# A decoder's last stage as jobs in the slots of its second layer's attentions, where it was a loop behind them

## The chip, the cores and the metric

One core of a Trainium2 chip. The metric is the device time of one execution in microseconds, the median of the runs shown; all data is float32.

## The reference, cut to what matters

Eight batches of 128 tokens of width 128 go through two layers. Each step is `x = layernorm(x + f(x))`:

```python
x = ln(x + L0_attn(x)); x = ln(x + L0_xattn(x, ctx)); x = ln(x + L0_ffn(x))   # ffn: 8 experts, top 1, capacity 160
x = ln(x + L1_attn(x)); x = ln(x + L1_xattn(x, ctx)); x = ln(x + L1_ffn(x))

def L1_ffn(x):                                  # per token; 16 experts of width 64, top 2, and a shared one
    shared = silu(x @ ws_gate) * (x @ ws_up) @ ws_down
    scores = sigmoid(x @ gate_w.T)
    w, idx = top_k(scores, 2); w = w / (w.sum(-1) + 1e-20) * 2.5
    route = zeros(T, 16).at[rows, idx].set(w)
    g, u = x @ w_gate[e], x @ w_up[e]           # all 16 experts, for every token
    return sum_e(route[:, e] * ((silu(g) * u) @ w_down[e])) + shared
```

The second layer's attentions have 16 heads: the own one 8 wide (its softmax weights are summed to one factor for each token's own values), the cross one 64 wide over 77 context tokens and a null key. The cross attention's input and output go through a norm that first divides by the row's maximum. Only L1_ffn is computed at another place after the change.

## The kernel before, in words

The work of a layer is cut into **units** of four heads of one batch: 32 units "a" of own attention and 32 "x" of cross attention. `unit_slots` (L111) lays them in one order, in the second layer ten a-units, then x and a in turn, then the last ten x-units alone (from slot 54 on); slot n is the one whose unit is scored there. In slot n PE computes the scores of unit n into one of two score banks, turns the probabilities of unit n-3 and multiplies those of unit n-4 by the values. VectorE takes the maximum of unit n (L917), then sums of unit n-1 (L930, L938); ScalarE makes the four exponentials of unit n (L782) and copies turned probabilities out (L789); POOL scales the probabilities of x-units (L1318).

Everything else is a **job**: projections and turns (`qa`, `ka`, `va`, `xa`, `xx`, `ta`, `ya`, `yx`) laid by hand in slots by `plan` (L162). The jobs of the whole kernel form one sequence and take two PSUM banks in turn, `job_ps[index % 2]`; job j waits on PE until job j-2 is emptied by its engine ("s" for ScalarE, "v" for VectorE). All engines walk the same slots in order: units first, then the slot's jobs, then (VectorE) its `stats`; POOL takes scalings, then its own list. There is no other scheduling: an instruction that waits holds all that stand behind it on its engine.

For batch k of the second layer the cross attention's product `yx` is copied to y_x (L1019), then VectorE makes the statistic `sz`, POOL `after_x` (norm by row maximum, gain, residual), VectorE `sx`, POOL `norm_x` and, for another batch, `take` (the copy of the next tile, two or more batches on, into cur_a, L1304), which PE turns as job `xa` (L582). y_x of batch k stands in slot 21, 29, 37, 45, 53, 60, 64 and 68.

Behind the last slot each engine enters its own loop for the last stage (`pe_ffn`, `act_ffn`, `dve_ffn`, `gp_ffn`), pipelined over two batches: PE turns a tile, computes gates, shared products (L430) and four products 512 wide, in four banks of their own (the score and flip banks); ScalarE takes tanh of two of them (L893), VectorE makes `(tanh + 1) * g` (L1197) and `* u` (L1204) between the small steps of the top-2 choice (L1208 to L1244); POOL scales by the route (L1426); PE turns the result in the value banks (L753) and multiplies down; VectorE adds the residual and takes statistics, POOL norms, SyncE stores 64 KB.

## Time and profile before

| | us |
|---|---|
| median of 3 runs (625.97 to 639.98) | 625.99 |
| the profiled execution, its own time | 629.73 |
| its span, first to last instruction | 627.9 |
| busy: PE 537.3, VectorE (DVE) 308.4, ScalarE (ACT) 287.5, POOL 206.6 | |
| mean granted clock of PE | 0.881 |

Times in the rows are from the span's start. Two PE rows (one matmul each for high and low part) make one float32 product; ends of PE rows are modelled and overlap, so starts are the surer figures. A granted clock of 1.00 is 2.4 GHz, 0.50 is 1.2 GHz. The second layer runs from 340 to about 546 us, the loop of the last stage from there to the end. "idle before <- X" is the engine's idle time ahead of a row and who ended it.

### The profile page before, as it was taken

Reading aid. Unit: us, or ns where it says so; the run is one execution under the profiler, and the core shown is the slowest. Engines: PE = TensorE matmul, PEld = TensorE weight load, DVE = VectorE, ACT = ScalarE, POOL = GpSimd, SP = SyncE. Lnnn points to the kernel's source line nnn. Section 1 sums busy time; section 2 is a strip of 40 time slices with the busy share of each in tenths; the row PEclk is TensorE's granted clock in tenths of the full one; section 3 lists DMA queues with packets and bytes.
Section 4 is the critical chain, followed back from the end, with each engine's and each line's share of the span. In section 5 each row is a group of like instructions: output and inputs, shape, how many; then the busy total and the mean of one; then the engine's idle time right before and its main releaser. Section 6 shows DMA issues by size and latency. Waiting matters only on the chain. (4 is left out here: it accounts for less than half of the span.)

```text
span 627.9 us, 10338 instructions
## 1 busy us (share of the span) xinstructions
PE 537.3 (86%) x3348; PEld 386.9 (62%) x3348; DVE 308.4 (49%) x881; ACT 287.5 (46%) x939; POOL 206.6 (33%) x384
## 2 busy tenths in 40 slices
PE   4999889999999999889832877989889868789994
PEld 4866555777778776454832766668667636547663
DVE  1333334645645666230215463665555743168882
ACT  2545445666666643236200453665565754223330
POOL 2000011323313443032016013463563674434443
PEclk9699999999999999979985665797697987889997
DMA  8900000000000000002541000000000000000000
GB/s 317 336 2 0 1 2 0 3 1 1 1 2 1 1 2 2 1 9 68 154 139 25 0 2 0 2 1 2 1 2 1 2 1 1 0 1 9 7 5 13
DMA packets 12208, 17.53 MB, mean 28 GB/s; under 512 B 897, under 2 KB 9729, under 8 KB 11777
## 3 DMA queue, kind: packets, MB, share of 16 engines
q1 hardware_dynamic: 11650, 15.89, 7.5%
q0 software_dynamic: 512, 1.05, 0.6%
q8 instruction: 26, 0.43, 0.3%
q14 instruction: 20, 0.16, 0.1%
HBM read 14.58 MB, written 2.36 MB: 27 GB/s over the span
## 5 line engine op out<-in xcount | busy, mean ns | idle before, releaser
L782 ACT ACTIVATE probs<-bank,negmax 128x128 f32<-128x128 f32 (+2 forms) x512 | 135.4, 351 | 69.9 <-DVE negmax L917 69.1
L917 DVE TENSOR_REDUCE negmax<-bank 128x4 f32<-128x512 f32 (+2 forms) x128 | 73.8, 577 | 93.6 <-PE bank L430 93.2
L1318 POOL TENSOR_TENSOR probs<-probs,xinv 128x308 f32<-128x308 f32 (+1 forms) x64 | 44.9, 704 | 126.2 <-DVE xinv L933 125.8
L430 PE MATMUL bank<-k_a,q_a 40*128 40x128 f32 (+1 forms) x512 | 82.9, 313 | 3.3 <-ACT probs L782 2.3
L430 PEld LDWEIGHTS bank<-k_a,q_a 40*128 40x128 f32 (+1 forms) x512 | 70.2, 213 | 17.6 <-issue 9.9
L430 PE MATMUL bank<-xt_a,attn_sb 128*128 128x128 f32 x384 | 65.0, 329 | 6.0 <-DMA attn_sb<-attn 3.7
L496 PE MATMUL bank<-const_sb,probs 128*128 128x128 f32 (+2 forms) x384 | 64.2, 293 | 4.1 <-POOL probs L1318 4.0
L430 PEld LDWEIGHTS bank<-xt_a,attn_sb 128*128 128x128 f32 x384 | 59.1, 237 | 11.7 <-issue 5.7
L789 ACT COPY probs_t<-bank 128x512 f32<-128x512 f32 (+1 forms) x64 | 37.6, 587 | 53.4 <-PE bank L496 53.4
L496 PEld LDWEIGHTS bank<-const_sb,probs 128*128 128x128 f32 (+2 forms) x384 | 44.7, 141 | 21.3 <-POOL probs L1318 6.1
L430 PE MATMUL bank<-g_x,xt_x 128*128 128x308 f32 (+1 forms) x128 | 52.6, 497 | 3.2 <-ACT xt_x L819 1.7
L430 PE MATMUL bank<-probs_t,v_x 77*64 77x128 f32 (+1 forms) x512 | 47.1, 310 | 2.8 <-ACT mixt_x L797 1.9
L430 PE MATMUL bank<-ctx_all,ffn_sb 128*128 128x308 f32 x128 | 44.2, 462 | 4.2 <-ACT k_a L828 1.7
L430 PEld LDWEIGHTS bank<-probs_t,v_x 77*64 77x64 f32 (+1 forms) x512 | 30.1, 150 | 24.5 <-issue 19.5
L828 ACT ACTIVATE k_a<-bank,kb_scaled 128x128 f32<-128x128 f32 x96 | 27.4, 369 | 25.0 <-PE bank L430 24.3
L430 PE MATMUL bank<-cross_sb,mixt_x 128*128 128x128 f32 x256 | 35.3, 295 | 2.1 <-ACT mixt_x L797 2.1
L430 PE MATMUL bank<-ffn_sb,xt_a 128*128 128x512 f32 (+2 forms) x96 | 35.8, 524 | 1.1 <-ACT xt_a L884 1.1
L430 PEld LDWEIGHTS bank<-cross_sb,mixt_x 128*128 128x128 f32 x256 | 32.4, 206 | 6.0 <-issue 5.8
L1281 POOL TENSOR_TENSOR rstd<-ve,minus_half 128x1 f32<-128x1 f32 x56 | 31.8, 568 | 10.3 <-POOL ve L1280 10.3
L430 PEld LDWEIGHTS bank<-ctx_all,ffn_sb 128*128 128x128 f32 x128 | 21.1, 194 | 22.2 <-ACT g_x L560 7.8
L430 PE MATMUL bank<-cross_sb,ctx_all 128*77 128x512 f32 x64 | 32.8, 649 | 1.3 <-ACT k_a L828 1.1
L560 ACT ACTIVATE g_x<-bank 128x308 f32<-128x308 f32 x40 | 17.2, 431 | 30.7 <-PE bank L430 30.0
(184 smaller groups left out, 752.6 us busy)
## 6 DMA issues: line engine op xcount, KB each, us to landing
cross_sb<-cross SPq DMA_DIRECT2D x2, 2113.5 KB, 14.5
w_sb<-w SPq DMA_DIRECT2D x16, 256.0 KB, 4.9
ffn_sb<-ffn SPq DMA_DIRECT2D x1, 1672.0 KB, 8.1
attn_sb<-attn SPq DMA_DIRECT2D x2, 512.0 KB, 6.1
attn_sb<-attn SPq DMA_DIRECT2D x1, 772.0 KB, 19.1
slots_dram<-hidden SPq DMA_DIRECT2D x1, 640.0 KB, 19.3
outs_dram<-slot_out SPq DMA_DIRECT2D x2, 320.0 KB, 4.3
out<-cur_x SPq DMA_DIRECT2D x8, 64.0 KB, 1.5
```

What stands on the lines that cost most here:

```text
L430: return nc.tensor.matmul(out_ap, lhs, rhs, start=first, stop=last)
L496: last = nc.tensor.transpose(flip_ps[u.turn % 2][0:keys, i * P:(i + 1) * P], probs[:, u.ring, i, 0:keys], ident)
L560: return nc.scalar.mul(to, part, X_SCALE)
L782: last = nc.scalar.activation(probs[:, u.ring, i, 0:keys], scores[:, i, :], ACT.Exp, bias=negmax[:, u.par, i:i + 1])
L789: nc.scalar.copy(probs_t[0:keys, turned, :, :], flip_ps[turned][0:keys, :].rearrange("p (h t) -> p h t", h=GROUP))\
L828: last = nc.scalar.activation(k_a[:, first + i, :], ps[:, i * P:(i + 1) * P], ACT.Identity, scale=cfg["scale"], bias=kb_scaled[:, 4 * n + ...
L917: nc.vector.tensor_reduce(negmax[:, u.par, :], scores_of(layer, u), axis=AX_X, op=ALU.max, negate=True)\
L1281: step(gp.tensor_tensor(rstd[:], ve[:], minus_half[:], ALU.pow))
L1318: gp.tensor_tensor(part, part, xinv[:, u.ring, :].unsqueeze(2).to_broadcast([P, GROUP, keys_of(layer, u)]), ALU.mult)\
```

## The change

The four loops are gone. `plan_ffn` lays the last stage of batch k as eleven jobs, four steps of `stats` and two entries for POOL into slots 5 to 16 after the slot of `yx`. For slot s = slot of yx + 5: ft (turn) s, fgate s+1, best s+2, without s+3, fg0 fu0 and second s+4, fg1 fu1 and route s+5, fs s+6, routes (POOL) s+7, fh0 fh1 s+8, fd s+10, norm_f (POOL) s+11. So batch 0 stands in slots 26 to 37, 3 in 50 to 61, 4 in 58 to 69, 5 in 65 to 76, 6 in 69 to 80, 7 in 73 to 84; there are 90 slots instead of 74. Within a slot a list keeps the order in which `plan` put its entries: those of earlier batches first. The products now use the two job banks, where they had eight banks. y_f, out_sb and two xt_f tiles lie in slot_out, which is free by then, as xt_a, y_a and cur_x are in use; PE turns the tile straight from xres, so that POOL's copy falls away. The loads and the eight stores stay, the stores unrolled. The routing steps are the same operations, in four groups with a wait before each dependent one.

```diff
@@ -156,7 +156,26 @@
 
     if name[0] in "mg" or (name[0] == "v" and name != "va"):
         return "sv"[at % 2]
-    return "v" if name[0:2] in ("qa", "va", "ba", "ya", "yx", "nk") else "s"
+    return "v" if name[0:2] in ("qa", "va", "ba", "ya", "yx", "nk", "fg", "fu", "fd") else "s"
+
+
+def plan_ffn(put, jobs, stats, pool, at, k):
+
+    put(jobs, at, "ft", k)
+    put(jobs, at + 1, "fgate", k)
+    put(stats, at + 2, "best", k)
+    put(stats, at + 3, "without", k)
+    put(stats, at + 4, "second", k)
+    for c in range(2):
+        put(jobs, at + 4 + c, f"fg{c}", k)
+        put(jobs, at + 4 + c, f"fu{c}", k)
+    put(stats, at + 5, "route", k)
+    put(jobs, at + 6, "fs", k)
+    put(pool, at + 7, "routes", k)
+    for c in range(2):
+        put(jobs, at + 8, f"fh{c}", k)
+    put(jobs, at + 10, "fd", k)
+    put(pool, at + 11, "norm_f", k)
 
 
 def plan(layer):
...
@@ -203,9 +222,9 @@
         put(pool, end + 1, "after_x", k)
         if layer:
             put(stats, end, "sz", k)
-            if k < BATCHES - 1:
-                put(stats, end + 2, "sx", k)
-                put(pool, end + 3, "norm_x", k)
+            put(stats, end + 2, "sx", k)
+            put(pool, end + 3, "norm_x", k)
+            plan_ffn(put, jobs, stats, pool, end + 5, k)
     return jobs, stats, pool
...
@@ -376,7 +395,8 @@
         outs_dram = nc.dram_tensor("outs_dram", (SLOTS, D), F32).ap()
 
 
-        xt_f, y_f, out_sb = xt_a, y["a"], cur_x
+        xt_f, y_f, out_sb = slot_out[:, 0:2, :], slot_out[:, 2, :], slot_out[:, 3, :]
+        bns_f, mv_f = sb("bns_f", [P, 6]), sb("mv_f", [P, 2])
         gate_sb = sb("gate_sb", [P, E2 + 2 * M2])
 
         tanh_g = w1_sb[:, 0:2, :]
...
@@ -564,6 +582,38 @@
+
+        def pe_ffn_job(pe, s, ps, name, k):
+            wg, wu, wd = (cut(ffn_sb, F_COLS, n) for n in ("wg", "wu", "wd"))
+            xt, c = xt_f[:, k % 2, :], int(name[2]) if name[2:].isdigit() else 0
+            if name == "ft":
+                pe.wait_ge(s["normed_x"], k + 1)
+                return nc.tensor.transpose(ps[:, 0:P], xres[:, k, :], ident)
+            if name == "fgate":
+                if k == 0:
+                    pe.wait_ge(in_ffn, 16)
+                done(pe, 1, "ft", k)
+                mm(ps[:, 0:E2], xt, cut(ffn_sb, F_COLS, "gate"))
+                return mm(ps[:, E2:E2 + 2 * M2], xt, cut(ffn_sb, F_COLS, "ws"))
+            if name[0:2] == "fg":
+                return mm(ps[:, :], xt, wg[:, c * BANK:(c + 1) * BANK])
+            if name[0:2] == "fu":
+                return mm(ps[:, :], xt, wu[:, c * BANK:(c + 1) * BANK])
+            if name == "fs":
+                pe.wait_ge(f["hid_s"], k + 1)
+                return nc.tensor.transpose(ps[0:M2, 0:P], hid_s2[:], ident)
+            if name[0:2] == "fh":
+                pe.wait_ge(f["routed"], k * 2 + (1 + c))
+                for i in range(4):
+                    last = nc.tensor.transpose(ps[:, i * P:(i + 1) * P], hid_r[:, c, i * P:(i + 1) * P], ident)
+                return last
+            done(pe, 1, "fs", k)
+            mm(ps[:, 0:D], ht_s[:], wd[0:M2, 8 * D:9 * D], True, False)
+            for c in range(2):
+                done(pe, 1, f"fh{c}", k)
+                for i in range(4 * c, 4 * c + 4):
+                    last = mm(ps[:, 0:D], ht[:, i, :], wd[:, i * D:(i + 1) * D], False, i == 7)
+            return last
...
@@ -804,12 +802,28 @@
+        def act_squash(act, k):
+
+            done(act, 1, "fgate", k)
+            nc.scalar.activation(r16["exp"][:], gate_sb[:, 0:E2], ACT.Exp, scale=-1.0).then_inc(f["exp"], 1)
+            nc.scalar.activation(tanh_s[:], gate_sb[:, E2:E2 + M2], ACT.Tanh, scale=0.5).then_inc(f["tanh_s"], 1)
+
+            if name[0:2] == "fg" and name != "fgate":
+                act.wait_ge(job, j.index + 1)
+                nc.scalar.activation(tanh_g[:, int(name[2]), :], ps[:, :], ACT.Tanh, scale=0.5).then_inc(f["tanh"], 1)
+            if name == "ft":
+                last = nc.scalar.copy(xt_f[:, j.batch % 2, :], ps[:, 0:P])
+            elif name == "fs":
+                last = nc.scalar.copy(ht_s[:], ps[0:M2, 0:P])
+            elif name[0:2] == "fh":
+                c = int(name[2])
+                last = nc.scalar.copy(ht[:, 4 * c:4 * c + 4, :], ps[:, :].rearrange("p (n t) -> p n t", n=4))
...
@@ -836,6 +850,9 @@
                     act_unit_flip_out(act, layer, s, slot.flipped)
                 if slot.scored:
                     act_unit_exp(act, layer, s, slot.scored)
+                for name, k in slot.stats:
+                    if name == "best":
+                        act_squash(act, k)
                 for j in slot.jobs:
                     act_job(act, layer, s, j)
...
@@ -977,9 +960,90 @@
+        N_ROUTE = 13
+
+        def dve_route(dve, name, k):
+
+            rev = cut(const_sb, C_COLS, "rev16")
+
+            def after_step(n):
+                dve.wait_ge(f["chain"], k * N_ROUTE + n)
+
+            if name == "best":
+                dve.wait_ge(f["exp"], k + 1)
+                nc.vector.tensor_scalar(r16["sum"][:], r16["exp"][:], 1.0, None, ALU.add).then_inc(f["chain"], 1)
+                dve.wait_ge(f["tanh_s"], k + 1)
+                nc.vector.scalar_tensor_tensor(hid_s[:], tanh_s[:], 1.0, gate_sb[:, E2:E2 + M2], ALU.add, ALU.mult).then_inc(f["w"], 1)
+                after_step(1)
+                nc.vector.reciprocal(r16["score"][:], r16["sum"][:]).then_inc(f["chain"], 1)
+                dve.wait_ge(f["w"], k * 2 + 1)
+                if k > 0:
+                    dve.wait_ge(job, OF_NAME[1, "fs", k - 1].index + 1)
+                nc.vector.scalar_tensor_tensor(hid_s2[:], hid_s[:], 0.5, gate_sb[:, E2 + M2:], ALU.mult, ALU.mult)\
+                    .then_inc(f["hid_s"], 1)
+                after_step(2)
+                nc.vector.tensor_reduce(r1["m1"][:], r16["score"][:], axis=AX_X, op=ALU.max).then_inc(f["chain"], 1)
+            elif name == "without":
+                after_step(3)
+                nc.vector.scalar_tensor_tensor(r16["w1"][:], r16["score"][:], r1["m1"][:], rev, ALU.is_equal, ALU.mult).then_inc(f["chain"], 1)
+                after_step(4)
+                nc.vector.tensor_reduce(r1["x1"][:], r16["w1"][:], axis=AX_X, op=ALU.max).then_inc(f["chain"], 1)
+                after_step(5)
+                nc.vector.tensor_scalar(r16["one1"][:], r16["w1"][:], r1["x1"][:], None, ALU.is_equal).then_inc(f["chain"], 1)
+                after_step(6)
+                nc.vector.scalar_tensor_tensor(r16["rest"][:], r16["one1"][:], -4.0, r16["score"][:], ALU.mult, ALU.add).then_inc(f["chain"], 1)
+            elif name == "second":
+                after_step(7)
+                nc.vector.tensor_reduce(r1["m2"][:], r16["rest"][:], axis=AX_X, op=ALU.max).then_inc(f["chain"], 1)
+                after_step(8)
+                nc.vector.scalar_tensor_tensor(r16["w2"][:], r16["rest"][:], r1["m2"][:], rev, ALU.is_equal, ALU.mult).then_inc(f["chain"], 1)
+                nc.vector.tensor_scalar(r1["sum"][:], r1["m1"][:], r1["m2"][:], 1e-20, ALU.add, ALU.add).then_inc(f["chain"], 1)
+                after_step(10)
+                nc.vector.tensor_reduce(r1["x2"][:], r16["w2"][:], axis=AX_X, op=ALU.max).then_inc(f["chain"], 1)
+                nc.vector.reciprocal(r1["inv"][:], r1["sum"][:]).then_inc(f["chain"], 1)
+            else:
+                after_step(12)
+                nc.vector.tensor_scalar(r16["two"][:], r16["w2"][:], r1["x2"][:], r1["m2"][:], ALU.is_equal, ALU.mult).then_inc(f["chain"], 1)
+                after_step(13)
+                nc.vector.scalar_tensor_tensor(r16["sum"][:], r16["one1"][:], r1["m1"][:], r16["two"][:], ALU.mult, ALU.add)\
+                    .then_inc(f["w"], 1)
+                dve.wait_ge(f["w"], k * 2 + 2)
+                if k > 0:
+                    dve.wait_ge(f["routed"], k * 2)
+                nc.vector.tensor_scalar(r16["route"][:], r16["sum"][:], r1["inv"][:], 0.5 * ROUTE_SCALE, ALU.mult, ALU.mult)\
+                    .then_inc(f["route"], 1)
+
+        def dve_ffn_job(dve, j, ps):
+            name, k = j.name, j.batch
+            if name == "fgate":
+                nc.vector.tensor_copy(gate_sb[:], ps[:, 0:E2 + 2 * M2]).then_inc(evicted["v"], 1)
+            elif name[0:2] == "fg":
+                c = int(name[2])
+                dve.wait_ge(f["tanh"], k * 2 + (1 + c))
+                nc.vector.scalar_tensor_tensor(tanh_g[:, c, :], tanh_g[:, c, :], 1.0, ps[:, :], ALU.add, ALU.mult)\
+                    .then_inc(evicted["v"], 1)
+            elif name[0:2] == "fu":
+                c = int(name[2])
+                done(dve, 1, f"fg{c}", k)
+                if k > 0:
+                    dve.wait_ge(f["routed"], k * 2 - (1 - c))
+                nc.vector.tensor_tensor(hid[:, c, :], tanh_g[:, c, :], ps[:, :], ALU.mult).then_inc(evicted["v"], 1)
+            else:
+                if k > 0:
+                    dve.wait_ge(f["normed"], k)
+                nc.vector.tensor_tensor(y_f, ps[:, 0:D], tile_of(k), ALU.add).then_inc(evicted["v"], 1)
+                wait_done(dve, j)
+                nc.vector.bn_stats(bns_f[:], y_f).then_inc(f["st"], 1)
+                hold(dve, f["st"], k + 1)
+                nc.vector.bn_aggr(mv_f[:], bns_f[:]).then_inc(f["mv"], 1)
...
+            if name[0] == "f":
+                dve.wait_ge(job, j.index + 1)
+                dve_ffn_job(dve, j, ps)
...
@@ -1363,6 +1323,27 @@
+        def gp_routes(gp, k):
+
+            hold(gp, f["route"], k + 1)
+            n = BANK // M2
+            for c in range(2):
+                if k > 0:
+                    hold(gp, job, OF_NAME[1, f"fh{c}", k - 1].index + 1)
+                gp_done(gp, 1, f"fu{c}", k)
+                gp.tensor_tensor(hid_r[:, c, :].rearrange("p (e m) -> p e m", e=n), hid[:, c, :].rearrange("p (e m) -> p e m", e=n),
+                                 r16["route"][:, c * n:(c + 1) * n].unsqueeze(2).to_broadcast([P, n, M2]), ALU.mult)\
+                    .then_inc(f["routed"], 1)
+
+        def gp_norm_f(gp, k):
+
+            hold(gp, f["mv"], k + 1)
+            step = steps_of(gp, f["gp"], k, 2)
+            gp_scale(gp, step, mv_f[:, 1:2])
+            if k > 0:
+                hold(gp, f["out"], k * 16)
+            gp.tensor_scalar(out_sb, y_f, mv_f[:, 0:1], rstd[:], ALU.subtract, ALU.mult).then_inc(f["normed"], 1)
```

Left out of the diff are the removed lines: `pe_ffn`, `act_ffn`, `dve_ffn`, `gp_ffn` and `gp_ffn_take`, the last of which was called in the layer's slots for batches 0 and 1, and the lines that now dispatch to the new functions.

## Rows read from the trace of the kernel before

**Rows 1.** the page's busy tenths in 40 slices of 15.7 us: PE busy, and its granted clock.

```profile
PE   4999889999999999889832877989889868789994
...
PEclk9699999999999999979985665797697987889997
```

**Rows 2.** stretches: busy us (count) of PE, PEld, DVE, ACT, POOL; clock; DMA.

```profile
436.00:459.50 23.50, 21.44 (x129) 16.05 (x128) 13.40 (x40) 13.20 (x47) 12.10 (x25) 0.78 0.00 0
...
483.20:500.00 16.80, 14.67 (x112) 10.78 (x111) 12.47 (x38) 11.91 (x42) 11.45 (x23) 1.00 0.01 1
...
500.00:523.50 23.50, 17.78 (x96) 11.57 (x95) 10.48 (x37) 10.99 (x40) 12.71 (x25) 0.78 0.00 1
...
523.50:537.40 13.90, 11.49 (x73) 8.34 (x73) 5.08 (x18) 6.06 (x20) 7.33 (x14) 0.75 0.00 1
...
537.40:627.90 90.50, 73.73 (x369) 48.11 (x366) 59.24 (x214) 24.72 (x70) 40.30 (x68) 0.91 0.02 6
```

**Rows 3.** the same view, of short stretches of the layer and of the loop.

```profile
445.00:455.00 10.00, 10.00 (x44) 7.23 (x45) 5.02 (x14) 4.31 (x18) 4.23 (x9) 0.51 0.00 0
...
465.00:468.50 3.50, 1.86 (x13) 1.24 (x12) 2.77 (x8) 2.04 (x9) 2.89 (x6) 1.00 0.00 0
...
567.40:599.90 32.50, 32.42 (x166) 21.00 (x164) 28.47 (x102) 10.61 (x32) 15.74 (x25) 1.00 0.03 8
...
489.00:492.40 3.40, 2.37 (x19) 1.52 (x19) 3.05 (x9) 2.50 (x11) 2.66 (x5) 1.00 0.01 2
```

**Rows 4.** order of time (start us, duration us, engine, line), a rhythm's chain.

```profile
459.49 0.29 DVE L1019 COPY y_x<-bank 128x128 f32<-128x128 f32 x1 [1.31 <-PE bank L585]
...
468.64 0.45 PE L582 MATMUL bank<-const_sb,cur_a 128*128 128x128 f32 x1 [0.45 <-POOL cur_a L1304]
```

**Rows 5.** the same view, r_sum of VectorE and routes of POOL.

```profile
549.10 0.17 DVE L1208 TENSOR_SCALAR r_sum<-r_exp 128x16 f32<-128x16 f32 x1 [0.28 <-ACT r_exp L889]
...
575.01 2.04 POOL L1426 TENSOR_TENSOR w_sb<-w_sb,r_route 128x512 f32<-128x512 f32 x2 [3.74 <-DVE r_route L1244]
...
576.31 0.77 DVE L1208 TENSOR_SCALAR r_sum<-r_exp 128x16 f32<-128x16 f32 x1 [0.28 <-ACT r_exp L889]
...
584.36 0.79 DVE L1208 TENSOR_SCALAR r_sum<-r_exp 128x16 f32<-128x16 f32 x1 [0.28 <-ACT r_exp L889]
```

**Rows 6.** order of time, PE in one turn of the loop.

```profile
577.08 1.04 PE L753 MATMUL bank<-const_sb,w_sb 128*128 128x128 f32 x8
...
578.50 2.05 PE L430 MATMUL bank<-ffn_sb,w_sb 128*128 128x128 f32 x16
...
580.39 4.05 PE L430 MATMUL bank<-ffn_sb,xt_a 128*128 128x16 f32 x12
```

**Rows 7.** groups over three loops (count, busy us, mean ns, idle before).

```profile
L1197 DVE SCALAR_TENSOR_TENSOR w_sb<-w_sb,bank 128x512 f32<-128x512 f32 x6 | 4.1, 686 | 0.0
...
L893 ACT ACTIVATE w_sb<-bank 128x512 f32<-128x512 f32 x6 | 3.3, 584 | 0.2 <-PE bank L430 0.2
```

**Rows 8.** the same view, maxima and exponentials in one rhythm.

```profile
L917 DVE TENSOR_REDUCE negmax<-bank 128x4 f32<-128x512 f32 x4 | 2.7, 686 | 4.0 <-PE bank L430 4.0
...
L782 ACT ACTIVATE probs<-bank,negmax 128x128 f32<-128x128 f32 x16 | 4.6, 373 | 0.4 <-DVE negmax L917 0.4
```

**Rows 9.** order of time, places from slot 53 to the end.

```profile
500.01 0.29 DVE L1019 COPY y_x<-bank 128x128 f32<-128x128 f32 x1 [1.27 <-PE bank L585]
...
516.12 0.31 PE L585 MATMUL bank<-const_sb,cur_x 128*128 128x128 f32 x1 [2.30 <-POOL cur_x L1294]
...
537.53 0.29 DVE L1019 COPY y_x<-bank 128x128 f32<-128x128 f32 x1 [4.23 <-PE bank L430]
...
546.04 0.29 DVE L1019 COPY y_x<-bank 128x128 f32<-128x128 f32 x1 [2.24 <-POOL xres L1286]
...
607.95 0.31 DVE L1170 COPY gate_sb<-bank 128x144 f32<-128x144 f32 x1 [0.20 <-issue]
...
619.04 3.49 PE L430 MATMUL bank<-ffn_sb,w_sb 128*128 128x128 f32 x16
```

235 lines of the change are left out of this document (17 added, 218 removed).

## The prediction

> **What bounds the kernel now.** The busy tenths by slice show one engine high nearly everywhere, PE, and its granted clock low in slices 22 to 36, which are the second layer and the start of the last stage [rows 1]. The windows, cut where VectorE copies a batch's cross-attention product (y_x), show the second layer in its rhythm: some 23.6 us for a batch (the rhythm behind the one shown is alike, 23.7), PE busy 21.4 of them at a mean clock of 0.78, VectorE 13.4, ScalarE 13.2, POOL 12.1 [rows 2]. Behind the layer stand 90.5 us with the products of all eight batches [rows 2]. So the work moves from a stretch where PE and VectorE are both nearly full to one where only PE is, and PE only because it runs slowly.
>
> The clock: in every rhythm PE has one thin stretch (busy 1.86 of 3.5 us), and then runs at 1.2 GHz for some ten microseconds, full to the brim (10.00 of 10.00) [rows 3]. At 2.4 GHz those ten would be about five; a batch of the layer is thus 21.4 - 5.1 = 16.3 us of PE. The thin stretch is the chain that decides the rhythm: y_x copied at 459.49, normed twice by POOL with a VectorE statistic between, taken into cur_a, and turned by PE at 468.64, 9.15 us later [rows 4].
>
> The last stage's loop has a period of 8.06 us (two VectorE steps of neighbouring batches at 576.31 and 584.36) [rows 5]; PE is busy all of it at full clock, VectorE 28.47 of 32.50 [rows 3].
>
> **What the change moves.** Per batch PE gets a turn (0.3), the gates and the four wide products (4.05 in one merged row), turn of the shared half (0.3), eight turns of the routed half (1.04 merged) and the down products (about 2.05 plus 0.3 for the shared one) [rows 6]; less the overlaps of their ends, 7.7 us. VectorE gets two pairs of 0.69 us passes and some twenty small steps, 28.47 / 4.03 loops = 7.1 us [rows 3, 7]. ScalarE gets two passes of 0.58, two copies of as much, four small ones: 3.4 [rows 7]. POOL gets the two passes of routes (2.04) and the last norm, some 1.7: 3.7, less nothing that stood in the layer [rows 5]. The stores are the same eight from SyncE's queue, behind which nothing stands. The unrolling takes loop branches away, of which I count nothing: no row shows one on the path.
>
> Walking the new lists, batch k's products start five slots behind its y_x: 0 to 3 stand wholly among attentions, 4 ends in slot 68, 5, 6 and 7 start in slots 65, 69 and 73, with no attention left but the drain of the last units. Now by stretches.
>
> *Up to y_x of batch 1 (436.1).* Only ft, the gates, best and without of batch 0: some 2 us of VectorE before its y_x statistics. **+2** (0 to 4).
>
> *Two full rhythms, slots 29 to 45.* Floor: PE 16.3 + 7.7 = 24.0 at full clock. VectorE comes to 13.4 + 7.1 = 20.5, POOL 12.1 + 3.7 = 15.8, ScalarE 16.6, so PE alone could set 24. But every queue is in order and all products share two banks. I walked one rhythm, from y_x's end, with the durations of the rows [rows 6 to 8] (a max is 0.69 or, for the cross units, some 0.5; four exponentials 1.0 to 1.1). VectorE copies y_x, does the four steps of "without" (1.0, ahead of the y_x statistic in the list), the statistic (until 2.35), the max of slot 30, row sums and weights of a finished group (1.5); ScalarE's exponentials end at 3.8 and its tanh of fg0 at 4.4; VectorE frees the first bank at 5.1. PE had run xx, scores, values, fg0 and fu0 by 3.05 and stands until 5.15 for va's bank: 2.1 idle. In slot 31 the tanh stands behind four exponentials behind a 0.69 max behind "second": banks free at 10.35 and 11.1, two stops of 0.6. The y_x statistic sx is listed after fg1, fu1 and route, so it ends at 12.6 (before, about 6.5 after the copy); norm and take follow to 15.1, and the turn of the next tile at 15.15 instead of 9.15. PE idles 1.9 there. Then routes (2.04) stand in POOL behind the take, so fh0 and fh1 wait, 0.8, and flips, mixed and the last banks cost about 1.5 more. Idle sum 7.5, of which 0.5 is covered by PE's overlap of ends: **31 us** a rhythm against 23.4 and 23.7, **+15** for the two. What keeps it from 24 is not work but the handshake of PE, tanh and two VectorE passes over two banks. Ends: 24.5 and 35 (with ten microseconds at half clock on top).
>
> *Slots 45 to 53* lack the next batch's q, k, v (about 2.3 us of PE), 16.8 before, PE 14.67 of it at full clock [rows 2]: the same walk gives 26.5, **+9.7** (20.5 to 30).
>
> *Slots 53 to 60*, 23.7 before: batch 3's products, then the own attention of batch 7, whose chain (statistic sx, norm, routes, after_a, statistic, norm_a) is walked to 24.0 where the trace has 516.12 - 500.01 = 16.1, from y_x of batch 4 to the turn of xx, with 2.3 us of idle PE ahead of it [rows 9]; PE then has fd's 2.3 and yx's 2.0 in front of the next y_x, at half clock for part, 9.8. **+10** (+3 to +14).
>
> *Slots 60 to 64*, 13.8 before, PE loosely filled: VectorE's queue with fg and fu gives 15.4. **+1.6** (0 to 4).
>
> *From y_x of batch 6 to the end*, 90.4 before. Chain: y_x 6 to y_x 7 was 8.5 (537.53 to 546.04) [rows 9], now 9.9, since fd and best stand between; norm chain of batch 7 behind fg, fu, route of 5 until 20; ft of batch 7 behind fh0, fh1, fg0, fu0 of its forerunners until 25. From there to the last store 32.4: gates, the two pairs at VectorE's pace with batch 6's between, routes 2.04, turns, down products, norm and store. In the loop, the last gate copy (607.95) to the end (627.9) takes 20 [rows 9], the walk's counterpart is about 26 with batch 6's ends in it. PE has only some 23 us of work in 57, so it will fall to half clock more than once, as for the last down product (3.49 for 2.05) [rows 6, 9]: I add 3. **60**, so **-30.4** (50 to 70).
>
> Sum: 2 + 15 + 9.7 + 10 + 1.6 - 30.4 = **+7.9 us**. The profiled execution has a span of 627.9 and took 629.73; the new one comes to 637.6. The median of the runs shown, 625.99, is 0.994 of the profiled one: **634 us**, 1.3% more.
>
> **A rule against the row.** r_sum, sixteen numbers wide, takes 0.17 us in the first batch and 0.77 in the loop, where it ends at 577.08, just as POOL's routes end (575.01 + 2.04) [rows 5]. The trace thus has one blocked step of 0.6 per batch. The Trainium skill (SBUF — State Buffer, "SBUF: two separate sides") says that the pair of ports is an exclusive lock: a VectorE operation in a two-port mode or with two SBUF inputs and a GpSimd operation that reads SBUF exclude each other for the whole instruction. This trace agrees, by that 0.77.
>
> **Rivals.** (1) *The banks do not bind*: PE runs ahead enough, stays full, and its clock stays up as in the loop [rows 3]. For it: 489 to 492.4 has PE at 2.37 of 3.4 and the clock holds [rows 3]; in the first layer PE is at 9 and clock 9 throughout [rows 1]. Rhythms 25, then 21.5, 28, 14 and a tail of 55: 2 + 3 + 4.7 + 4.3 + 0 - 35.4 = -21, or 604. (2) *Slower: the clock falls in every rhythm*, at one place: PE's stop for va's bank and again for the turn of the next tile. The wide products then take twice 0.86, and PE, not VectorE, sets the slots behind. It decides as soon as these two stops let the clock fall where now only the last one does, just before slot 31's wide products. Rhythms 35, then 30, 37, 17, tail 68: 2 + 23 + 13.2 + 13.3 + 3.2 - 22.4 = +32, or 656. (3) *POOL blocks VectorE*: the routing chain's small steps now run beside POOL's scaling and norms (0.7 and 0.8 each, POOL busy half of a rhythm). Two collisions of 0.6 for each of eight batches beyond the one of today, half of them on the path: +5 on my sum, 639. By the one blocked row, which the change moves away from routes, it would be nothing. By the Trainium skill's lock (the same page) it would be this. (4) *Even*: the walk is too strict by 1.5 us a rhythm and the tail by 4: no change, 626; this lies within the forecast's range.
>
> **Chances.** Forecast with (4) 0.50, spread from 622 to 645; rival (1) 0.20; (2) 0.15; (3) 0.15. A change of 2%, about what a measurement of this kernel can tell, is 613.5 and 638.5. Faster: (1) and little else, 0.20. Slower: (2) 0.15, more than half of (3) 0.09, the upper end of the forecast 0.12: 0.36. Within: 0.44. The range leaves out a tenth at each side: 608 to 653.
>
> **What would show it.** Right: distances of y_x copies of 30 to 32 us for batches 1 to 3; on PE idle ahead of va and of the turn of xa, released by fg0's VectorE pass and POOL's take; ScalarE's tanh waiting behind the exponentials; from y_x of batch 6 to the end about 60. Rival 1: distances near 25 and the clock at 1.0 from slot 30 on. Rival 2: half clock in most windows of the layer and distances of 34 or more. Rival 3: r_sum and hid_s passes of 0.5 and more beside POOL rows that end together with them. The prediction is wrong above all if PE's waits for a bank are short, or if the tail, where I have three batches in two banks, takes 75 rather than 60.

## The result, and the profile after

The changed kernel takes 646.43 us, median of four runs (642.94 to 648.58), against 630.06 for the kernel before beside it (625.97 to 639.98, four runs): a ratio of 1.025, 95% interval 1.018 to 1.032. The change makes the kernel slower; whether by 2% or more, the interval leaves open. (Ratios, here and below, are estimates with their intervals and not quotients of two medians.) The forecast was 634, 1.3% slower, range 608 to 653. Its profiled execution took 647.58 with a span of 645.8, which is 10.0 us above the 635.8 that my sum gives for the span.

The page of the changed kernel, part 2, busy tenths and granted clock in 40 slices of the span:

```profile
PE   5999999999999999898708959897989897888664
PEclk9799999999999999979957556979776958799777
```

Slices 22 to 36 look like those of [rows 1]: PE is full or nearly so, and the clock is down. What was the loop's stretch (8 and 9, above a clock of 9) is now a thin tail at 7.

The windows of the changed kernel, cut at the same y_x copies as [rows 2] (window, its length, then busy us and instructions of PE, PEld, DVE, ACT, POOL, granted clock, DMA share, GB/s):

```profile
435.50:468.30 32.80, 29.20 (x169) 21.52 (x168) 19.58 (x65) 15.84 (x55) 15.78 (x30) 0.84 0.01 3
468.30:502.50 34.20, 32.04 (x168) 22.94 (x168) 19.74 (x64) 15.95 (x55) 15.78 (x30) 0.75 0.01 3
502.50:535.10 32.60, 29.70 (x152) 21.41 (x151) 18.86 (x63) 14.54 (x50) 14.72 (x28) 0.74 0.01 2
535.10:567.80 32.70, 26.48 (x137) 17.86 (x136) 16.34 (x58) 13.82 (x49) 15.73 (x30) 0.79 0.01 3
567.80:581.80 14.00, 12.27 (x82) 7.72 (x81) 10.27 (x40) 7.48 (x24) 8.55 (x17) 1.00 0.02 5
581.80:590.90 9.10, 8.86 (x79) 7.32 (x78) 3.04 (x17) 3.89 (x11) 6.72 (x13) 1.00 0.01 3
590.90:645.80 54.90, 31.42 (x115) 18.82 (x113) 19.84 (x76) 9.03 (x21) 17.06 (x28) 0.80 0.02 5
```

The other engines' busy times are as the walk had them: VectorE 19.6 (20.5 forecast), ScalarE 15.9 (16.6), POOL 15.8 (15.8). PE should have been busy some 24 us in each of the first two rows at full clock; it is busy 29 and 32, at a mean clock of 0.84 and 0.75. And the tail behind y_x of batch 7 is 54.9 us long with PE busy 31.4.

What PE waits for in these rhythms, timeline of the changed kernel, PE alone, only rows with a wait (start, us, engine, line, operation, and in brackets the idle time before and its releaser):

```profile
440.13 0.49 PE L448 MATMUL bank<-attn_sb,xt_a 128*128 128x128 f32 x2 [1.59 <-DVE w_sb L1023]
446.04 0.33 PE L656 MATMUL bank<-const_sb,mix_a 128*128 128x128 f32 x1 [0.49 <-DVE w_sb L1030]
449.07 0.46 PE L448 MATMUL bank<-attn_sb,mixt_a 128*128 128x128 f32 x2 [1.05 <-ACT mixt_a L835]
449.85 0.45 PE L632 MATMUL bank<-const_sb,cur_a 128*128 128x128 f32 x1 [0.32 <-POOL cur_a L1264]
...
472.90 0.49 PE L448 MATMUL bank<-attn_sb,xt_a 128*128 128x128 f32 x2 [1.58 <-DVE w_sb L1023]
```

The first is the stop for va's bank, forecast at 2.1 us and measured at 1.59: VectorE's pass on fg0's bank (L1023) releases it. The turn of the next tile (L632) was forecast to cost 1.9 of idle PE and costs 0.32. In the second rhythm it stands at 484.20, 15.9 us behind y_x; I had 15.15.

### The profile page after: what moved, and what is told of

The parts are those of the page before. It is cut to its first block and busy times, and to the rows that moved or that the text cites. A ratio compares the mean times of both kernels' runs of the same rounds, so it can differ in the third digit from the quotient of the medians.

```text
span 645.8 us, 10074 instructions
## 1 busy us (share of the span) xinstructions
PE 548.8 (85%) x3348; PEld 396.2 (61%) x3348; DVE 302.9 (47%) x881; ACT 288.5 (45%) x939; POOL 205.7 (32%) x376
## 5 line engine op out<-in xcount | busy, mean ns | idle before, releaser
L448 PE MATMUL bank<-k_a,q_a 40*128 40x128 f32 (+1 forms) x512 | 85.8, 319 | 2.5 <-ACT probs L780 1.6
L448 PEld LDWEIGHTS bank<-k_a,q_a 40*128 40x128 f32 (+1 forms) x512 | 72.6, 218 | 16.3 <-issue 10.7
L448 PE MATMUL bank<-ffn_sb,slot_out 128*128 128x512 f32 (+2 forms) x96 | 42.3, 568 | 3.5 <-DVE w_sb L1023 2.1
L448 PEld LDWEIGHTS bank<-probs_t,v_x 77*64 77x64 f32 (+1 forms) x512 | 29.5, 147 | 23.1 <-issue 20.2
L1241 POOL TENSOR_TENSOR rstd<-ve,minus_half 128x1 f32<-128x1 f32 x56 | 32.0, 571 | 10.3 <-POOL ve L1240 10.3
L448 PE MATMUL bank<-cross_sb,mixt_x 128*128 128x128 f32 x256 | 32.4, 280 | 2.5 <-ACT mixt_x L795 2.0
L448 PEld LDWEIGHTS bank<-ctx_all,ffn_sb 128*128 128x128 f32 x128 | 20.3, 188 | 22.6 <-ACT g_x L578 8.6
L448 PEld LDWEIGHTS bank<-cross_sb,mixt_x 128*128 128x128 f32 x256 | 29.9, 192 | 5.6 <-issue 5.0
L578 ACT ACTIVATE g_x<-bank 128x308 f32<-128x308 f32 x40 | 17.3, 432 | 30.4 <-PE bank L448 29.6
## 6 DMA issues: line engine op xcount, KB each, us to landing
cross_sb<-cross SPq DMA_DIRECT2D x2, 2113.5 KB, 13.5
```

Of the source, the lines that this page charges most:

```text
L448: return nc.tensor.matmul(out_ap, lhs, rhs, start=first, stop=last)
L578: return nc.scalar.mul(to, part, X_SCALE)
L1241: step(gp.tensor_tensor(rstd[:], ve[:], minus_half[:], ALU.pow))
```

## The experiments

Distances between the y_x copies are used beside the times. The first copy lies anywhere from 410.2 to 417.1 us in these traces; from 410.4 to 417.1 in those whose edits all stand behind it, so that most of this is no edit's doing, and a whole time carries it. Each row of the table is one execution. The two traces of the kernel before differ by 0.9, 0.7 and 5.4 us in their first three distances, so a difference of 1 us between two rows is no more than one kernel shows by itself. Theory A is my forecast's: the hand-overs between the queues over two banks set the distances. B: TensorE's half clock does. C: POOL blocks VectorE. D, put later: TensorE's work does, at whichever clock. In the table the columns are y_x of batches 1 to 2, 2 to 3, 3 to 4, 4 to 5, 5 to 6, 6 to 7, and y_x of batch 7 to the end.

```
                      1-2   2-3   3-4   4-5   5-6   6-7   end   | time, ratio to before
before (forecast's)  23.4  23.7  16.8  23.7  13.8   8.5  81.9
before, second trace 22.5  23.0  22.2  24.1  13.9   8.5  82.4  | 633.4 (one run)
changed              32.8  34.2  32.6  32.6  14.0   9.1  54.9  | 646.4  1.025
e_third_bank         29.5  33.2  34.5  34.1  13.7   9.9  51.2  | 646.3  1.023
e_fill_after         30.7  30.7  28.6  33.3  13.9   9.1  54.9  | 640.4  1.011
e_fill_third         30.4  30.5  28.1  33.1  13.6   9.9  50.4  | 636.6  1.011
e_fill_third_all     29.6  30.1  28.3  29.9  13.7  13.1  51.7  | 634.8  1.009
e_short_products     34.4  31.1  34.9  32.9  15.0   8.5  50.9  | 647.3  1.029
e_short_filled       29.5  28.4  27.0  32.7  14.5   9.0  46.5  | 625.0  0.996
e_fill_before        22.7  20.0  19.6  23.2  12.4   8.5  82.5  | 626.5  0.997
e_fill_before_all2   21.2  20.0  20.6  23.0  12.7   8.5  80.4  | 620.6  0.989
e_two_in_slots       22.5  23.0  22.4  29.1  16.2  14.3  68.8  | 631.8  0.999  (this trace: 635.9)
e_fill_two           21.2  20.0  17.4  28.1  16.7  12.8  66.7  | 620.3  0.985
```

**A third bank.** One bank of the value products becomes a job bank; the value products of the second layer have one bank instead of two.

```diff
-        cfg, ps, name, k = LAYERS[layer], job_ps[j.par], j.name, j.batch
-        if j.index >= 2:
-            wait_done(pe, JOBS[j.index - 2])
+        cfg, ps, name, k = LAYERS[layer], jobs_in[j.bank], j.name, j.batch   # (*job_ps, value_ps[1]) in turn
+        if j.before:                                                         # the job before it in the same bank
+            wait_done(pe, j.before)
...
-            return value_ps[u.turn % 2] if layer else value_ps[u.kind == "x"]
+            return value_ps[0] if layer else value_ps[u.kind == "x"]
```

> The changed kernel, with three banks for the jobs of the second layer's slots in place of two; the cross-attention's value products, which had two banks, now use one. Theory A (the handshake over two banks is what a rhythm costs): the waits of 1.58 us before each va end, the job banks stop binding, and the distances between the y_x copies of batches 1 to 5, 32.8, 34.2, 32.6 and 32.7 us in the changed kernel, fall to 27 to 30 each: some 15 us less in all, 631 us. Theory B (the half clock is the price, and latency chains, not banks, thin out TensorE's work): each distance falls by 1.5 us at most, 640 to 645 us. Theory C (POOL blocks VectorE): no change, 646 us.

646.25 us, ratio 1.023 (1.015 to 1.032). Windows of this kernel, the first three rhythms:

```profile
438.40:467.90 29.50, 26.49 (x169) 19.37 (x168) 19.45 (x64) 15.90 (x55) 15.78 (x30) 0.88 0.01 3
467.90:501.10 33.20, 29.93 (x168) 22.26 (x168) 19.55 (x64) 15.95 (x55) 15.81 (x30) 0.79 0.01 3
501.10:535.60 34.50, 32.58 (x152) 24.53 (x151) 18.93 (x63) 14.65 (x50) 15.12 (x28) 0.65 0.01 3
```

The waits ahead of va are gone, but the four long distances add up to 131.3 us against 132.2. The third row has 16 instructions fewer than the second and is the longest: its clock is 0.65. What theory A expected, 27 to 30 us each and 631 us, did not come. But the edit moved PE's waits and did not remove them. New ones came in their place, the next hand-overs of the same queues (timeline of this kernel, PE):

```profile
447.82 0.33 PE L662 MATMUL bank<-const_sb,mix_a 128*128 128x128 f32 x1 [1.44 <-DVE w_sb L1029]
451.64 0.76 PE L454 MATMUL bank<-attn_sb,mixt_a 128*128 128x128 f32 x2 [1.56 <-ACT mixt_a L841]
```

The first of these is again a wait for VectorE's pass on fg's bank, now of the job `ta`. Over the four distances PE's waits for other engines sum to 14.6 us in the changed kernel and to 15.2 in this one. So this run shows that the stop at va was not what set the distances, and not what they would be without hand-overs. (A time unchanged at 646 is also what theory C expects; the durations of VectorE's steps, further down, answer that one.) Only behind y_x of batch 6 is there a gain, 61.0 us to the end against 64.0.

**Fillers.** To raise the clock without taking work away, PE gets products whose result nobody reads.

```diff
+        def pe_fill(pe, layer, s, name, nxt):
+            for _ in range(FILL.get(name, 0) if layer and nxt and nxt.scored else 0):
+                pe.wait_ge(s["probs"], nxt.scored.nth - 1)
+                mm(score_ps[nxt.scored.par][:, 0:256], ident, const_sb[:, 0:256])
...
                for j in slot.jobs:
+                    if slot.scored and slot.scored.nth > 28:
+                        pe_fill(pe, layer, s, j.name, nxt)
                     pe_job(pe, layer, s, j)
```

> The changed kernel, with filler products (identity by 256 columns of constants, f32, into the bank of the next slot's scores, which they don't alter for anyone) ahead of some jobs of the slots from 29 on: three ahead of va, two ahead of ya, one ahead of ta and of xa; the output is unchanged. Theory B (the half clock is the price and comes of thin stretches): TensorE stays at full clock for most of slots 29 to 53, the distances of 32.8, 34.2 and 32.6 us fall to 28 to 30, and the time to about 635 us. Theory A (handshake): the fillers lie in waits or delay, the distances stay or grow by up to 2 us each: 646 to 652 us.

> The kernel before, with the same filler products from slot 29 on: two ahead of ya, one ahead of ta and one ahead of xa; output unchanged. Theory B: the two half-clock stretches of some 10 us in its rhythms shrink or end, the distances of 23.4 and 23.7 us between the y_x copies of batches 1, 2 and 3 fall to 20 to 22, and the time to about 618 us. Theory A: the rhythm is bound by the chain through ya and xa, and the fillers add up to 1 us a batch: 628 to 633 us.

The changed kernel falls to 640.35 (1.011, 1.002 to 1.021). Its windows:

```profile
441.40:472.10 30.70, 29.28 (x182) 21.79 (x182) 19.57 (x64) 15.73 (x55) 15.72 (x30) 0.94 0.01 3
472.10:502.80 30.70, 29.30 (x183) 21.81 (x182) 19.59 (x64) 15.73 (x55) 15.73 (x30) 0.94 0.01 3
502.80:531.40 28.60, 26.68 (x164) 19.06 (x163) 18.77 (x64) 14.34 (x50) 14.64 (x28) 0.94 0.00 1
```

PE runs 12 to 15 instructions more than in the changed kernel's rows and is done 2.1, 3.5 and 4.0 us sooner, at 0.94 in place of 0.84, 0.75 and 0.74. That is theory B, with some 10 us of it. The fourth distance does not follow, 33.3 us for 32.6, with PE busy only 26.0 of it; 3.5 of the rest is one wait for POOL's cur_x. The kernel before comes to 626.49 (0.997, 0.993 to 1.001), which is not the 618 of theory B; but where its clock is up, a rhythm of 23 us takes 20.0:

```profile
459.40:479.40 20.00, 18.34 (x137) 14.10 (x136) 13.30 (x39) 13.07 (x47) 12.13 (x25) 1.00 0.01 2
```

Its 45 to 53, at 19.6 us, stood above the forecast's 16.8, which called for a second trace of the kernel before.

> The kernel before once more, for a second trace of it: does the distance of 16.8 us at full clock between the y_x copies of batches 3 and 4 come again, which the forecast took as its base? Theory B (the clock falls by the chance of where thin stretches lie): it may be 20 to 22 us at a clock of 0.7 to 0.85 this time, as it was 22.4 and 19.6 in the two kernels that leave those slots as they were. If not, 16.8 comes again and the other kernels' longer distance is their edit's doing.

```profile
457.60:480.60 23.00, 21.00 (x128) 15.64 (x128) 13.27 (x39) 13.13 (x47) 12.16 (x25) 0.78 0.00 1
480.60:502.80 22.20, 20.65 (x112) 15.61 (x111) 12.79 (x39) 11.89 (x42) 11.53 (x23) 0.69 0.01 2
```

The same slots, the same 112 instructions of PE as in the row of [rows 2], 20.65 us busy at 0.69 in place of 14.67 at 1.00. The 16.8 was one outcome of this kernel and 22.2 is another.

**Both together**, three banks and fillers (none ahead of va).

> The changed kernel with three job banks and with the fillers (two ahead of ya, one ahead of ta and of xa, none ahead of va), output unchanged. With the third bank alone the first of these distances was 29.5 us at a mean clock of 0.88, the others 33.2, 34.5 and 34.1 at 0.79, 0.65 and 0.75; with fillers alone they were 30.7, 30.7, 28.6 and 33.3 at 0.94 to 0.85. If bank waits and clock both cost: 28 to 29, 28 to 29, 27, 32, and 630 to 635 us. If the bank waits cost nothing at full clock: as with the fillers alone, 639 to 642 us.

636.61 us, ratio 1.011 (1.004 to 1.018). The four long distances are 122.1 us against 123.3 with fillers alone, and there are three fillers a batch fewer. With the clock up, the third bank is worth 0.3 us a rhythm, which is less than two traces of one kernel differ by, and 3.7 behind y_x of batch 6 (60.3 against 64.0; 3.0 without fillers): there the banks do bind. The two kernels with three banks also show the fillers' effect most plainly: 646.25 us without them (644.33 to 648.24), 636.61 with them (635.64 to 637.31).

**Less work.** Shorter products, the same jobs, copies and waits, first in the changed kernel, then in the one with three banks and fillers.

```diff
-                return mm(ps[:, :], xt, wg[:, c * BANK:(c + 1) * BANK])
+                return mm(ps[:, 0:P], xt, wg[:, c * BANK:c * BANK + P])     # wu alike
...
-                for i in range(4 * c, 4 * c + 4):
+                for i in (4 * c, 4 * c + 3):
                     last = mm(ps[:, 0:D], ht[:, i, :], wd[:, i * D:(i + 1) * D], False, i == 7)
```

> The changed kernel with part of the last stage's products left out: of the gate and up products 128 of 512 columns each, of the down products four of eight; every job, copy, wait and the work of the other engines stays, the output of the stage is wrong by it. TensorE has some 4.3 us less to do a batch at the clock of the changed kernel (three quarters of 13.3 us and half of 7.9 us over three batches). Theory A (handshakes over the banks and the order set the distances): they fall by 1 us at most each, and the time to 640 us. Theory D (TensorE's own work sets them, at whichever clock): each of the four long distances falls by 4 to 6 us, and the time to 622 to 628 us.

647.32 us, 1.029 (1.022 to 1.037): nothing. Windows of this kernel:

```profile
434.60:468.90 34.30, 29.61 (x160) 22.79 (x160) 20.01 (x64) 15.83 (x55) 15.78 (x30) 0.70 0.01 3
468.90:500.00 31.10, 26.41 (x161) 20.07 (x160) 19.89 (x64) 15.83 (x55) 15.44 (x30) 0.78 0.00 1
500.00:534.90 34.90, 30.44 (x144) 23.35 (x143) 19.37 (x63) 14.54 (x50) 15.41 (x29) 0.61 0.02 5
```

PE has some two fifths of the moved work less to do (13.9 of 34.8 us over three batches at the changed kernel's clock, so 4.6 a batch where the expectation has 4.3). Yet it is busy for 86.5 us in these three stretches against 90.9, because the clock is 0.70, 0.78 and 0.61 in place of 0.84, 0.75 and 0.74; the sum of the distances is 100.3 us against 99.6. Theory D is refuted as it was put, and A is not shown either, since most of the time is spent in busy PE. Most of the work that was taken out came back as half clock.

> The three-bank kernel with fillers (636.6 us; 30.4, 30.5, 28.1 and 33.1 us for batches 1 to 5), and with the part of the last stage's products left out as in the shortened kernel: 128 of 512 columns of the gate and up products, four of eight down products; the stage's output is wrong by it. The shortened kernel without fillers was no faster than the changed one (34.4, 31.1, 34.9, 32.9 us) at a mean clock of 0.70, 0.78, 0.61 and 0.69. Theory B (the time went into the half clock, which took back what the shorter products gave): with the fillers the four distances fall by 2.5 to 3.5 us each against 636.6, to 622 to 628 us. Theory A (order and waits set the distances below TensorE's work): they stay within 1 us, 633 to 638 us.

625.02 us, 0.996 (0.992 to 1.000). Against the same kernel with full products the four distances fall by 0.9, 2.1, 1.1 and 0.4 us, the last one to 32.7, and the end by 3.9. (The first y_x lies 5.0 us earlier, which is chance.) That is between the two theories, and nearer to A for three of four; the whole time is in B's range, 622 to 628, by the early first y_x and the shorter end. Against the shortened kernel without fillers and with two banks the four distances are 4.8, 2.6, 7.9 and 0.3 us shorter and the time 22 us, at a clock of 0.88, 0.82, 0.87 and 0.79 in place of 0.70, 0.78, 0.61 and 0.69. The third bank alone took 1 us in sum off the changed kernel's, so most of this is the clock. PE idles 3.8 of the first 29.6 us:

```profile
434.30:463.90 29.60, 25.76 (x169) 19.50 (x168) 19.48 (x65) 15.70 (x56) 15.59 (x30) 0.88 0.00 1
```

So beneath PE's work there seems to be a second bound, the order of the queues, not far below the 29.5, 28.4 and 27.0 us of these three distances. The clock here was 0.79 to 0.88 and not full, so how much lower the order alone would allow stays open.

**Fillers everywhere.** In the kernel before, from slot 12 on, ahead of the last xx, in the drain and ahead of the loop.

> The kernel before with filler products in more places than the first filled one: two ahead of ya, one ahead of ta and xa from slot 12 on, seven ahead of the last xx, one ahead of each flip from slot 53 on, two in each slot from 64 on, and five ahead of the loop; output unchanged. Theory B (each half-clock stretch follows a stretch where TensorE had little to do, and costs about half its length): the distances of batches 0 to 4 fall to 20 each (22.9, 22.7, 20.0, 19.6 with the first fillers), that of batch 5 from 23.2 to 21, the end from 82.5 to 78 behind y_x of batch 7; 616 to 620 us. Theory A (order and chains bind, the clock is only their trace): the same as the first filled kernel or slower, 626 to 632 us.

893.94 us: by a slip this kernel had 64 fillers in each slot from 64 on. Its distances up to batch 5 could be read (19.7, 21.2, 20.0, 20.6 and 22.9 us, from batch 0 on). Its sister with the fillers as meant:

> The kernel before with the fillers of the run that went wrong, now with two in each slot from 64 to 68 and none behind them (the run before this one had 64 in each slot from 64 on), and five ahead of the loop; output unchanged. That run's distances up to y_x of batch 5 were 19.7, 21.2, 20.0, 20.6 and 22.9 us (the kernel before's, twice: 22.9, 23.4, 23.7, 16.8, 23.7 and 23.8, 22.5, 23.0, 22.2, 24.1), then 12.4, 8.5 and 79 us to the end are expected. Theory B (the clock): 614 to 620 us. Theory A (chains): given back by the fillers that delay work, 625 us or more.

620.58 us, ratio 0.989 (0.984 to 0.995): about 1% faster than the kernel before. The rhythms of batches 0 to 4 take 19.7 to 21.2, y_x of batch 7 stands at 536.1. The end, 80.4, gave only 2 of the 3 to 4 us expected. The same in the changed kernel with three banks:

> The changed kernel with three job banks and with fillers from slot 12 on and in its tail (ahead of fs, fh0, fd and ft from slot 66 on). The three-bank kernel with fewer fillers took 636.6 us, its distances were 24.3, 30.4, 30.5, 28.1, 33.1, 13.6, 9.9 and 50.4 us. Theory B: the first falls to 21, those of batches 1 to 4 stay, the tail falls by 3 us as its half-clock stretches go: 628 to 632 us. Theory A: the tail is a chain of waits for POOL and ScalarE in which TensorE's clock counts little, and the time stays at 633 to 637 us.

634.77 us, 1.009 (1.005 to 1.013). From batch 0 to 1 and from 4 to 5 it gains (22.1 for 24.3, 29.9 for 33.1), but behind y_x of batch 6 it takes 64.8 us where the kernel with fewer fillers took 60.3, at a clock of 0.90 in its last 51.7 in place of 0.79. The tail is a chain, and fillers delay it: y_x of batch 7 comes 3.3 us later behind that of batch 6, the three turns of the routed half stand 1.6 and 1.3 us further apart. From the last of these turns on the clock does give 1.6 us back (10.1 us to the end for 11.7). So the time is theory A's, but not because the clock costs nothing there. The timeline of the changed kernel's tail names its links, the turns of the routed half that wait for POOL's routes (L1334):

```profile
602.80 2.09 PE L608 MATMUL bank<-const_sb,w_sb 128*128 128x128 f32 x8 [4.61 <-POOL w_sb L1334]
608.12 0.33 PE L591 MATMUL bank<-const_sb,xres 128*128 128x128 f32 x1 [0.54 <-DVE w_sb L1023]
611.50 0.71 PE L448 MATMUL bank<-ffn_sb,slot_out 128*128 128x16 f32 x4 [0.62 <-DVE w_sb L1023]
619.19 2.09 PE L608 MATMUL bank<-const_sb,w_sb 128*128 128x128 f32 x8 [4.33 <-POOL w_sb L1334]
```

POOL's own list makes these waits. For the last batch, all engines:

```profile
628.35 0.23 DVE L1013 TENSOR_SCALAR r_route<-r_sum,r_inv 128x16 f32<-128x16 f32 x1
630.38 0.18 DVE L1038 BATCH_NORM_AGGREGATE mv_f<-bns_f 128x2 f32<-128x6 f32 x1
630.76 0.23 POOL L1240 TENSOR_SCALAR ve<-mv_f 128x1 f32<-128x1 f32 x1 [10.72 <-DVE mv_f L1038]
632.05 0.81 POOL L1345 TENSOR_SCALAR slot_out<-slot_out,mv_f,rstd 128x128 f32<-128x128 f32 x1 [0.31 <-POOL rstd L1241]
632.84 2.04 POOL L1334 TENSOR_TENSOR w_sb<-w_sb,r_route 128x512 f32<-128x512 f32 x2
634.02 2.09 PE L608 MATMUL bank<-const_sb,w_sb 128*128 128x128 f32 x8 [4.33 <-POOL w_sb L1334]
636.76 3.78 PE L448 MATMUL bank<-ffn_sb,w_sb 128*128 128x128 f32 x16
```

The route weights of batch 7 are ready at 628.58, and POOL is idle from 620.04 to 630.76. But its list for slot 80 names norm_f of batch 6 ahead of routes of batch 7, and norm_f waits for its statistic until 630.56; the routes start at 632.84, 4.3 us after they could. For batch 6, in slot 76, it is 4.7 us (613.30 to 618.01). What another order of that list would give is not tested.

**Two batches in slots, six in the loop.** The jobs of batches 0 and 1 stand in slots 52 to 63 and 58 to 69, where fewer units run; the loop of the kernel before, with its eight banks, does batches 2 to 7.

```diff
-            plan_ffn(put, jobs, stats, pool, end + 5, k)
+    for k in range(NS if layer else 0):                 # NS = 2, IN_SLOTS = (52, 58)
+        plan_ffn(put, jobs, stats, pool, IN_SLOTS[k], k)
...
+            pe_layer(pe, 1)
+            pe_ffn(pe)                                  # the loop over batches NS to 7, likewise on the other engines
```

> The last stage of batches 0 and 1 alone goes through slots 52 to 69, as the changed kernel's jobs do; batches 2 to 7 go through the loop of the kernel before, behind the slots, with its eight banks. Theory A (two banks and the order are what the jobs cost, and the drain, slots 53 to 69, has room): the slots get longer by 9 us from y_x of batch 4 to that of batch 5 at most and by 1 us behind it, the loop gets two turns of 8.06 us shorter: 618 to 623 us against some 628. Theory B (wherever the jobs go they thin TensorE and the clock falls): the slots get longer by 15 us and nothing is won: 627 us or more.

> Batches 0 and 1 of the last stage in slots 52 to 69, the other six in the loop, with the fillers of the filled kernel before up to slot 49, three ahead of the last xx, two in each slot from 64 to 68 and five ahead of the loop. If the two moved batches gain once the clock is held up: 3 to 8 us below the filled kernel before. If moved work costs in the slots what it saves in the loop: within 3 us of it.

631.78 us (0.999, 0.995 to 1.003) without fillers; 620.30 (0.985, 0.979 to 0.992) with them. Set from y_x of batch 4 on against the filled kernel before: 28.1 + 16.7 + 12.8 = 57.6 for 23.0 + 12.7 + 8.5 = 44.2 in the slots, 13.4 more; 66.7 for 80.4 behind them, 13.7 less. The fillers of the two kernels are not the same from slot 50 on. Without fillers, against the second trace of the kernel before, it is 13.2 more and 13.5 less. (The profiled execution's whole span, 619.9, is longer than the other's 616.5 by where its first y_x fell, 415.6 against 410.3.) Both kernels with fillers beat the kernel before, and what they share is the fillers. Moving two batches' products pays for itself and no more, even where there was most room, which is the outcome that theory B gave. Its reason is not shown: with fillers the three stretches run at 0.94, 1.00 and 1.00 and cost as much, so a falling clock is not the price there.

## Why the prediction was right and where it was wrong

The direction was right, the size was half of it: 1.3% forecast, 2.5% measured. The time lies within the range of 608 to 653, but above the 622 to 645 of the forecast proper, and that it came so near owes something to luck, as errors of either sign met in the sum. By the forecast's own signs it is mixed. The tail is near its 60, but the distances of batches 1 to 3, 32.8 and 34.2, lie above its 30 to 32 and nearer to the 34 and more of rival (2), and PE's waits for a bank were short, which it had named as the first sign of being wrong. The miss in the span is 10.0 us, and this is where it lies:

```
                               forecast  measured  miss
up to y_x of batch 1             438.1     435.5   -2.6
slots 29 to 45, two rhythms       62       67.0    +5.0
slots 45 to 53                    26.5     32.6    +6.1
slots 53 to 60                    33.7     32.6    -1.1
slots 60 to 64                    15.4     14.0    -1.4
y_x of batch 6 to the end         60       64.0    +4.0
```

*Two full rhythms.* The idle time of the walk was too large (7.5 us; PE idled 3.6 and 2.2) and PE's work too small (24.0; it was busy 29.2 and 32.0). The two errors nearly cancelled, and that is luck. The step that failed is the sentence that the handshake over two banks, "not work", keeps the rhythm from 24. Of the 67.0 us of the two rhythms PE was busy 61.2 and idle 5.8. The third bank took the largest stop away, other waits of the same size came in its place, and the sum of the four long distances stayed within 1 us. The fillers raised the clock and three of them fell by 2 to 4. I had "ten microseconds at half clock on top" as the upper end, with 35, and left it out of the sum; it belonged in the sum. The direct cause of that part is shown by the fillers. That the queues' order would hold the distances at not much less is indicated by the shortened kernel and not settled, since its clock was not full.

*Slots 45 to 53.* The increment was near and its base was not: +9.7 on 16.8. Against the second trace's 22.2 the changed kernel takes 10.4 more. The stretch is one in which the clock falls in some executions and not in others, and the row that I read had the lucky one. Over the whole layer the increments against the second trace are 10.3, 11.2, 10.4, 8.6, 0.1 and 0.6 us, forecast as 7.6, 7.3, 9.7, 10, 1.6 and 1.4.

*Slots 53 to 60 and 60 to 64* came as walked. The turn of xx of batch 7 was walked to 24.0 us behind y_x of batch 4 and stands at 22.6 (557.75), released by POOL's cur_x after a wait of 2.20.

*The tail.* The chain was the right one: ft of batch 7 was walked to 25 and came at 26.4 (608.12). From there it took 37.7 us rather than 32.4 + 3. The 3 for half clock was too small: in this stretch the eight turns take 2.09 us twice for 1.04, four wide rows 3.24 (621.07) for 1.98, the last down product 3.78 for 2.05 [rows 6], some 5 us. Fillers in the tail don't bring that back on balance, as they delay the chain. The third bank takes off 3.0 to 3.7, so waits for a bank with three batches in flight are part of the miss, and so may be the routes that stand behind norm_f in POOL's list; no run separates the two.

*The scale.* I took the median as 0.994 of the profiled execution, from three runs. Beside the later kernels the kernel before had medians of 630.1, 632.4, 630.8 and 629.5, so its profiled 629.73 was typical. That is 3.6 us of the miss in the time, less 1.2 by which the changed kernel's median lies below its profiled execution.

*Rivals.* (1), at a clock that stays up, is refuted: it was 0.74 to 0.84. (2), slower by the clock, had the mechanism: its distances of 35 are what the second rhythm (34.2) and the shortened kernel (34.4, 34.9) show, but its tail of 68 is not, and 656 is too much (626 and its +32 make 658). It placed the fall at va's stop and the turn; the first rhythm has it behind the turn alone, the second at both. (4) is refuted by the interval. (3), POOL blocking VectorE, is refuted: there are fewer such steps than before, not more. View by line, all eight executions of r_sum, min, median and max in ns, in the kernel before and then in the changed one:

```profile
L1208 DVE TENSOR_SCALAR r_sum<-r_exp x8: 174/782/986, 549.1 to 608.5; 128x16 f32<-128x16 f32 x8
```

```profile
L974 DVE TENSOR_SCALAR r_sum<-r_exp x8: 141/142/175, 431.8 to 615.6; 128x16 f32<-128x16 f32 x8
```

The blocked step went away with the loop. Among the routing steps of the changed kernel one longer row is left, r_w at 574.76, 0.42 us for 0.23, which ends as POOL's scaling of probabilities ends. In the changed kernel r_sum even runs under a POOL operation (timeline, around 498.8):

```profile
498.35 0.82 POOL L1254 TENSOR_SCALAR cur_x<-normed,mv_s,rstd_r 128x128 f32<-128x128 f32 x1 [0.21 <-POOL rstd_r L1253]
498.82 0.14 DVE L974 TENSOR_SCALAR r_sum<-r_exp 128x16 f32<-128x16 f32 x1
```

0.14 us, and POOL's pass takes 0.82 as elsewhere (0.81). The forecast weighed the Trainium skill's lock (SBUF — State Buffer, "SBUF: two separate sides"). By that rule, as I read it, with r_sum as an operation in a two-port mode, r_sum would have ended with POOL's pass at 499.17. This row shows no exclusion for this pair, a scalar pass of VectorE with one tensor in and one of POOL, and here the row decides; the blocked rows of before stood beside POOL's tensor by tensor product (L1426).

*What bounds the kernels.* Per batch of the last stage the loop spends 8.06 us [rows 5] with PE busy all the time [rows 3]. Each of the four stretches from y_x of batch 1 to that of batch 5 is 8.6 to 11.2 longer by the same products. PE was the full engine on both sides of the move, 21.4 of 23.4 us at the clock it had there, 0.78 [rows 2], and the whole of the loop's window [rows 3], and so there was next to no room to move into: against the second trace of before it is 31.9 us more between y_x of batches 1 and 4, 9.3 more up to that of batch 7, and 27.4 less at the end, 13.8 in all. Half clock is in both kernels, and it explains a part of the forecast's miss rather than what the change costs. With the same fillers from slot 29 on in both (three more a batch ahead of va in the changed one) it is 640.35 us against 626.49, with fillers nearly everywhere 634.77 (and three banks) against 620.58: some 14 us each, where it was 16 without. How much of these 14 is PE's work and how much the order of the queues is not separated.

## What to carry to other kernels

Work moved between two stretches that are full on the same engine gained nothing here: two batches moved cost what they saved, eight cost more. Look for the room on the engine that does the work, and count it at the clock that the target stretch has, not at full clock. Where that engine's clock is down, ask first what thin stretch goes ahead of it: 55 fillers took 1.1% off the kernel before, the reordering added 2.5%. And take a second trace of the kernel before, or read the clock of every row that serves as a base: one row at full clock, 16.8 us, was 22.2 in another execution.
